# State-space tables moved from GpSimd to VectorE, and four pieces of work put in another order

## The edit

The four table passes of GpSimd go to VectorE: `m2` ahead of the weights of the short convolution, the block angles behind `v2`. Where a constant was read from a spread tile (MAGIC), it becomes an immediate of `tensor_scalar`, and the two passes that added and subtracted it for the block angles become one. The complex coefficients are computed in levels: only the last instruction of a level is linked, and four more scratch tiles are used. `turn_back(0)` and `gate(0)` stand behind group 7. The table of the reciprocal square root is loaded ahead of the squares.

```diff
--- before.py
+++ after.py
@@ -286,6 +286,7 @@
         def act_norm(act, k, rms):
             if k in (3, 4):
                 act.wait_ge(pv_done, UG if k == 3 else UG + UL)
+            act.preload_act_table_set(RSQRT)
             for c in range(NCH):
                 if rms:
                     if k == 2:
@@ -296,7 +297,6 @@
                     act.wait_ge(dev_ready, ln_index[k] * NCH + c + 1)
                 act.activation(sq[:, tok(c)], X[:, tok(c)] if rms else dev[:, tok(c)], ACT.Square)\
                     .then_inc(square_ready, 1)
-            act.preload_act_table_set(RSQRT)
             for c in range(NCH):
                 act.wait_ge(var_ready, NCH * k + c + 1)
                 link(act, act.activation(y0[:, tok(c)], bank[4 + c][:, :], ACT.Abs_reciprocal_sqrt,
@@ -358,7 +358,6 @@
 
         h_in, weights_in, d_in, w_conv_ready = (sem(n) for n in ("h_in", "w_in_in", "d_skip_in", "w_conv_ready"))
         xz_ready, xz_out, xq_ready = sem("xz_ready"), sem("xz_out"), sem("xq_ready")
-        rates_ready = sem("rates_ready")
         turns_ready = sem("turns_ready")
         mag_arg, block_turns = sem("mag_arg"), sem("block_turns")
         kpad_clear, rho_ready = sem("kpad_clear"), sem("rho_ready")
@@ -484,15 +483,6 @@
                         ins.then_inc(out_ready, 1)
 
         def pool_ssm(pool):
-            pool.wait_ge(consts_in, 16)
-            pool.wait_ge(rates_ready, 1)
-            pool.tensor_tensor(m2, spread(A2, 2, Q + 1), spread(const(K_LROW, Q + 1), 1, 64), MUL).then_inc(mag_arg, 1)
-            magic = spread(const(K_MAGIC, NJ), 1, 64)
-            pool.wait_ge(turns_ready, 1)
-            link(pool, pool.tensor_tensor(sin_j, spread(FR2, 2, NJ), spread(const(K_JROW, NJ), 1, 64), MUL))
-            link(pool, pool.tensor_tensor(cos_j, sin_j, magic, ADD))
-            link(pool, pool.tensor_tensor(cos_j, cos_j, magic, SUB))
-            pool.tensor_tensor(sin_j, sin_j, cos_j, SUB).then_inc(block_turns, 1)
             pool.wait_ge(xy_ready, 1)
             for k in range(NG):
 
@@ -607,19 +597,22 @@
             dve.wait_ge(par_in, 16)
             exact_exp(dve, t1, ldt, dt2, None, (small[:, 24], small[:, 26], small[:, 27]), small[:, 25].bitcast(i32))
             link(dve, dve.tensor_tensor(W2, dt2, aim, MUL))
-            dve.tensor_tensor(A2, dt2, are, MUL).then_inc(rates_ready, 1)
-            dve.wait_ge(rates_ready, 1)
+            link(dve, dve.tensor_tensor(A2, dt2, are, MUL))
+            to_turns(dve, FR2, W2, t1).then_inc(turns_ready, 1)
+            dve.wait_ge(consts_in, 16)
+            dve.tensor_tensor(m2, spread(A2, 2, Q + 1), spread(const(K_LROW, Q + 1), 1, 64), MUL).then_inc(mag_arg, 1)
             dve.wait_ge(weights_in, 32)
             dve.tensor_tensor(w_conv, conv_row, spread(w_in[:, 0:DIN], 1, 4), MUL).then_inc(w_conv_ready, 1)
-            to_turns(dve, FR2, W2, t1).then_inc(turns_ready, 1)
             dve.wait_ge(turns_ready, 1)
-            dve.wait_ge(consts_in, 16)
-            lrow, magic = (spread(const(at, Q + 1), 1, 32) for at in (K_LROW, K_MAGIC))
+            lrow = spread(const(K_LROW, Q + 1), 1, 32)
             for h in range(2):
                 c = slice(32 * h, 32 * h + 32)
                 link(dve, dve.tensor_tensor(v2[:, c], spread(FR2[:, c], 2, Q + 1), lrow, MUL))
-                link(dve, dve.scalar_tensor_tensor(s2[:, c], v2[:, c], fixed(P_QUARTER), magic, ADD, ADD))
+                link(dve, dve.tensor_scalar(s2[:, c], v2[:, c], fixed(P_QUARTER), MAGIC, ADD, ADD))
                 dve.scalar_tensor_tensor(v2[:, c], s2[:, c], MAGIC, v2[:, c], SUB, SUB).then_inc(turns_ready, 1)
+            link(dve, dve.tensor_tensor(sin_j, spread(FR2, 2, NJ), spread(const(K_JROW, NJ), 1, 64), MUL))
+            link(dve, dve.tensor_scalar(cos_j, sin_j, MAGIC, MAGIC, ADD, SUB))
+            dve.tensor_tensor(sin_j, sin_j, cos_j, SUB).then_inc(block_turns, 1)
             link(dve, dve.tensor_tensor(scaled_rates[:, 0], A2, fixed(P_ONE, 64), MUL))
             link(dve, dve.tensor_tensor(scaled_rates[:, 1], A2, fixed(P_Q, 64), MUL))
             exact_exp(dve, scaled_rates, scaled_rates, ex2, em2, (exp_tmp[0], exp_tmp[1], small[:, 12:14]),
@@ -638,28 +631,29 @@
                     dve.wait_ge(xz_out, NCH)
                     dve.transpose(xq[:, 0].rearrange("p b c -> p (b c)"), u[:, 0, :]).then_inc(xq_ready, 1)
 
-            link(dve, dve.scalar_tensor_tensor(t1, SH2, -2.0, SH2, MUL, MUL))
-            link(dve, dve.tensor_tensor(t1, t1, EA, MUL))
-            link(dve, dve.tensor_tensor(NR, t1, EM1, ADD))
-            link(dve, dve.tensor_tensor(NI, EA, SN2, MUL))
-            link(dve, dve.tensor_tensor(t1, are, are, MUL))
+            dve.scalar_tensor_tensor(NR, SH2, -2.0, SH2, MUL, MUL)
+            dve.tensor_tensor(NI, EA, SN2, MUL)
+            dve.tensor_tensor(t1, are, are, MUL)
             link(dve, dve.tensor_tensor(t2, aim, aim, MUL))
+            dve.tensor_tensor(NR, NR, EA, MUL)
             link(dve, dve.tensor_tensor(t1, t1, t2, ADD))
-            link(dve, dve.reciprocal(t3, t1))
-
-            def cmul(re, im, ar, ai, br, bi, conj):
-
-                link(dve, dve.tensor_tensor(t1, ar, br, MUL))
-                link(dve, dve.tensor_tensor(t2, ai, bi, MUL))
-                link(dve, dve.tensor_tensor(re, t1, t2, ADD if conj else SUB))
-                link(dve, dve.tensor_tensor(t1, ai, br, MUL))
-                link(dve, dve.tensor_tensor(t2, ar, bi, MUL))
-                link(dve, dve.tensor_tensor(im, t1, t2, SUB if conj else ADD))
-
-            cmul(DBR, DBI, NR, NI, are, aim, True)
-            link(dve, dve.tensor_tensor(DBR, DBR, t3, MUL))
+            dve.reciprocal(t3, t1)
+            link(dve, dve.tensor_tensor(NR, NR, EM1, ADD))
+            r1, r2, r3, r4 = (small[:, n] for n in (22, 23, 24, 25))
+            dve.tensor_tensor(r1, NR, are, MUL)
+            dve.tensor_tensor(r2, NI, aim, MUL)
+            dve.tensor_tensor(r3, NI, are, MUL)
+            link(dve, dve.tensor_tensor(r4, NR, aim, MUL))
+            dve.tensor_tensor(DBR, r1, r2, ADD)
+            link(dve, dve.tensor_tensor(DBI, r3, r4, SUB))
+            dve.tensor_tensor(DBR, DBR, t3, MUL)
             link(dve, dve.tensor_tensor(DBI, DBI, t3, MUL))
-            cmul(CR, CI, DBR, DBI, cre, cim, False)
+            dve.tensor_tensor(r1, DBR, cre, MUL)
+            dve.tensor_tensor(r2, DBI, cim, MUL)
+            dve.tensor_tensor(r3, DBI, cre, MUL)
+            link(dve, dve.tensor_tensor(r4, DBR, cim, MUL))
+            dve.tensor_tensor(CR, r1, r2, SUB)
+            link(dve, dve.tensor_tensor(CI, r3, r4, ADD))
             dve.tensor_tensor(p1, CR, fixed(P_RE, 64), MUL)
             link(dve, dve.tensor_tensor(p2, CI, fixed(P_IM, 64), MUL))
 
@@ -717,10 +711,8 @@
                     dve.wait_ge(f_ready, 2)
                     dve.wait_ge(xz_out, MH * NCH)
                     dve.transpose(xq[:, 1].rearrange("p b c -> p (b c)"), u[:, 1, :]).then_inc(xq_ready, 1)
-                if k == 5:
-                    turn_back(0)
-                if k == 6:
-                    gate(0)
+            turn_back(0)
+            gate(0)
             turn_back(1)
             gate(1)
             dve.wait_ge(first_in, 16)
```

## The program it belongs to

```python
def _L0_attn_ref(hidden_states, in_proj_w, conv_w, conv_b, out_proj_w, log_dt, A_re, A_im, C_re, C_im, D_skip):
    xz = einsum('bld,ed->bel', hidden_states, in_proj_w)
    x, z = split(xz, 2, axis=1)
    x = silu(conv1d_4_taps(x, conv_w) + conv_b)
    dt = exp(log_dt)[:, None]
    A = A_re + 1j * A_im
    C = C_re + 1j * C_im
    dtA = dt * A
    dB = (exp(dtA) - 1.0) / A
    vand = exp(dtA[:, :, None] * arange(L))
    K = 2.0 * real(einsum('hn,hnl->hl', C * dB, vand))
    y = causal_convolution(x, K) + D_skip * x
    return einsum('bel,de->bld', y * silu(z), out_proj_w)

x = layernorm(x + _L0_attn_ref(x, ...))
x = layernorm(x + _L0_ffn_ref(x, ...))          # 64 experts, top 8
x = layernorm(x + _L1_attn_ref(x, ...))         # two attentions, each behind an rmsnorm
x = layernorm(x + _L1_ffn_ref(x, ...))          # 8 experts, top 1
```

## The kernel as it stood

| | |
|---|---|
| time, median of 3 runs | 821.27 us (820.28 to 823.19) |
| the profiled execution's own time | 823.19 us |
| its span in the trace | 821.3 us |
| busy: TensorE, VectorE, ScalarE, GpSimd | 621.0, 522.7, 414.3, 157.6 us |
| chain that ended last, by engine | PE 47%, DVE 29%, ACT 7%, issue 7%, DMA 4%, POOL 3% |
| 12.60 to 42.70 us: busy TensorE, VectorE, GpSimd | 29.95, 29.21, 20.94 us of 30.10 |
| 42.70 to 70.00 us: busy TensorE, VectorE, GpSimd | 9.82, 26.23, 3.22 us of 27.30 |

### Profiler output for the unedited kernel

How to read it: one execution, slowest core, us unless ns; L and a number is a source line. 1 busy time by engine, 2 the same in 40 slices (tenths; PEclk the granted TensorE clock), 3 DMA queues, 4 the chain that set the end, 5 groups by cost and what they waited for, 6 DMA issues and landing times.

```text
span 821.3 us, 12080 instructions
## 1 busy us (share of the span) xinstructions
PE 621.0 (76%) x4620; PEld 350.7 (43%) x4620; DVE 522.7 (64%) x968; ACT 414.3 (50%) x576; POOL 157.6 (19%) x147
## 2 busy tenths in 40 slices
PE   3936995865999999695899989934779947038991
PEld 1423774454787877222222222201423315037770
DVE  7999999589687767668453455135834566104775
ACT  2361110343577776735899989933546615103330
POOL 5710010339001000303000000002210000542654
PEclk9977997958899999867799999976979977559996
DMA  5004300200000000604610000000264100161530
GB/s 180 0 1 58 105 4 3 116 0 1 0 1 2 1 0 1 250 1 153 204 54 1 14 23 17 1 26 0 77 209 125 54 26 0 58 200 53 178 110 32
DMA packets 32425, 48.01 MB, mean 58 GB/s; under 512 B 13479, under 2 KB 18537, under 8 KB 31561
## 3 DMA queue, kind: packets, MB, share of 16 engines
q1 hardware_dynamic: 28737, 36.35, 14.0%
q0 software_dynamic: 3632, 10.90, 4.0%
HBM read 34.70 MB, written 10.34 MB: 55 GB/s over the span
## 4 chain that ended last, share of the span: by engine, by line
PE 47%; DVE 29%; ACT 7%; issue 7%; DMA 4%; POOL 3%; SPq 3%; POOLq 0%; ACTq 0%; DVEq 0%
PE banks L1312 7%; PE banks L1293 6%; PE banks L237 4%; ACT work L1345 4%; PE banks L238 4%; PE banks L239 4%; PE banks L1475 4%; DVE work L309 3%; PE banks L1485 3%; PE banks L1289 2%; DVE work L308 2%; PE banks L822 2%; POOL x_sorted L1564 2%; SPq L1094 1%; PE banks L279 1%
## 5 line engine op out<-in xcount | busy, mean ns | idle before, releaser
L1345 ACT ACTIVATE work<-banks 128x1024 f32<-128x1024 f32 (+2 forms) x192 | 173.4, 952 | 35.7 <-PE banks L1293 34.4
L1293 PE MATMUL banks<-half 32*128 32x512 f32 (+2 forms) x384 | 89.5, 490 | 14.6 <-POOL half L1038 6.7
L1312 PE MATMUL banks<-work,arena 128*32 128x512 f32 (+2 forms) x768 | 97.2, 579 | 2.6 <-DVE work L1382 2.1
L1293 PEld LDWEIGHTS banks<-half 32*128 32x128 f32 x384 | 35.7, 186 | 110.9 <-ACT work L1345 83.5
L1382 DVE TENSOR_TENSOR work<-work,cst 128x1024 f32<-128x1024 f32 x32 | 38.2, 1223 | 65.5 <-ACT work L1345 65.5
L899 ACT ACTIVATE arena<-banks,w_m_b 128x512 f32<-128x512 f32 x80 | 55.2, 690 | 44.9 <-PE banks L239 44.9
L237 PE MATMUL banks<-half 128*128 128x512 f32 x160 | 67.3, 421 | 4.0 <-ACT half L903 2.0
L238 PE MATMUL banks<-half 128*128 128x512 f32 x160 | 65.0, 406 | 0.0
L239 PE MATMUL banks<-half 128*128 128x512 f32 x160 | 64.8, 405 | 0.0
L960 DVE TENSOR_TENSOR arena<-arena,banks 128x512 f32<-128x512 f32 x64 | 44.0, 688 | 25.7 <-ACT arena L899 24.3
L883 DVE TENSOR_TENSOR half<-arena,half 128x512 fp32r<-128x512 f32 x74 | 52.8, 719 | 3.6 <-ACT half L909 2.2
(11 more groups left out here) (265 smaller groups left out, 1225.7 us busy)
## 6 DMA issues: line engine op xcount, KB each, us to landing
half<-q_parts SPq DMA_DIRECT2D x32, 256.0 KB, 3.9
q_parts<-half SPq DMA_DIRECT2D x16, 256.0 KB, 4.0
arena<-arena SPq DMA_DIRECT2D x64, 64.0 KB, 2.1
arena<-in_rope SPq DMA_DIRECT2D x2, 1536.0 KB, 8.5
half<-k_parts SPq DMA_DIRECT2D x16, 128.0 KB, 3.0
x_sorted<-in_empty SPq DMA_DIRECT2D x1, 1950.0 KB, 14.3
arena<-x_sorted SPq DMA_DIRECT2D x15, 130.0 KB, 3.8
w_m_w<-in_m_w SPq DMA_DIRECT2D x1, 1280.0 KB
```

Of the source, the lines that this page charges most:

```text
L1293: ins = pe.matmul(bank[kv][:, 0:4 * w].rearrange("p (h q) -> p h q", h=4), k_rows[n][r, b, k0:k0 + 128], q_rows[r, b, :, q0:q0 + w], start ...
L1312: ins = pe.matmul(bank[4 + o % 2][32 * kv:32 * kv + 32, 0:4 * w], vt[n][:, tile, kv, :], p[:, kv % 2 * CH:kv % 2 * CH + 4 * w], start=(kt ...
L1345: act.activation(p, two[hp][:, :, 0:4 * w], ACT.Exp, scale=HD ** -0.5).then_inc(exp_done, 1)
```

## Measured

New time over old: 0.9684, so faster.

The changed kernel takes 794.39 us, the median of 4 runs (793.35 to 796.36), against 820.78 us of the kernel before (4 runs, 820.28 to 823.19). That is a ratio of 0.9684 with a 95% interval of 0.9666 to 0.9703, or 26.4 us less by the medians.

The account below looks back on a forecast made before the run. VectorE was taken as the limit while the tables are built. Savings of 13.5 (tables and levels) + 4.3 (turn and gate) + 6 (table loads) = 24 us, less a little, gave 798 us, 8 times in 10 between 793 and 804 us.

Parts of the forecast that it names:

- The tables: While the tables are built: second exponential reached between 24.3 and 26.6 us instead of 37.55 us, about 12 us saved.
- the passes taken over: GpSimd's four table passes, on VectorE: over 2112 and 3 x 2048 elements, 2.3 and 6.6 us at the same rate.
- passes that are slowed: VectorE's table passes over 1056 elements: 1.26 us alone, 5.58 us while GpSimd runs; four of six slowed.
- The slower way that the prediction named: Table stage: VectorE's passes slow by themselves, some 43 us cost against about 12 gained, 852 us; slower end's chance 0.02.
- The unlinked levels: Complex coefficients: small instructions follow at 0.14 instead of 0.26 us, saving about 1.5 us more.
- Turn and gate: First half's, moved behind the last scan group: they fall into VectorE's 4.30 us wait for last outputs; 4.3 us saved.
- The table loads: All five normalisations: each load stands on the chain for 1.28 us, ScalarE is idle ahead of the squares; 6 us saved.
- The deduction: Taken from the 24 us sum: a little off for what the later stages may not pass on.

## Review

### Why the prediction was right

The kernel fell from 820.78 to 794.39 us; 798 us were forecast, with 793 to 804 us as the range. The main cause is that VectorE no longer waits for GpSimd while the tables are built. With the tables alone moved to VectorE the kernel took 807.77 us against 821.11 us, 13.3 us less. With the whole change, and GpSimd making passes of the old shapes into memory that nobody reads, it took 812.5 us, 18.1 us more than the changed kernel, and the second exponential started 15.45 us later.

- **The tables.** The prediction said that VectorE's queue would reach the second exponential between 24.3 and 26.6 us instead of 37.55 us, the lower end if the passes with an immediate were quicker. It came at 24.75 us, and those passes took 0.77 us against 1.25 us. The traces give the sum. Before, five of VectorE's passes took 4.39 to 5.58 us, which is 3.2, 3.3, 4.2, 4.3 and 4.2 us longer than passes of their kind take alone (1.22 to 1.26 us), 19.2 us in all, and one wait of 0.65 us for a DMA is gone too. VectorE pays about 8.1 us for the four passes that it takes over (2.27 + 2.32 + 1.26 + 2.21 us from start to start), and two passes that take 0.77 us with an immediate instead of 1.26 us give 1.0 us. 19.2 + 0.65 + 1.0 - 8.1 = 12.8 us, which is what the traces show. For the passes taken over the prediction counted 2.3 and 6.6 us "at the same rate"; by the 1.17 us from start to start that 1056 elements take in the trace before, they are 2.3 and 6.8 us, and they took 2.27 and 5.79 us, because one of the three later ones is quick (1.26 us).
- **How GpSimd held VectorE up.** The prediction spoke of passes that are slowed. The size was right, the picture was not. In the kernel with GpSimd passes that nobody needs, each blocked VectorE pass ended about its own length after the GpSimd pass in front of it (1.09, 1.11, 0.57 and 1.11 us), so it had stood still and then run at full speed. Those four were 15.4 us longer than alone, and they account for the second exponential starting 15.45 us later. The kernel before shows the same: a pass that VectorE began at 19.91 us ended at 25.36 us, 1.11 us after GpSimd's pass that ended at 24.25 us. This agrees with the Trainium skill's page "SBUF — State Buffer", "Who interferes with whom", which says that the two engines share a port pair by an exclusive lock held for the whole instruction. The slower way that the prediction named, VectorE's passes being slow by themselves, is refuted.
- **The unlinked levels.** The prediction gave 1.5 us to linking the small instructions for the complex coefficients less often. They took 6.40 us linked and 4.59 us in levels, so 1.8 us within that stage.
- **Turn and gate.** Forecast 4.3 us for the first half's turn and gate, since behind the last scan group they fall into VectorE's wait for the last outputs. Moved alone in the kernel before they gave 3.4 us (1.6 to 5.4 us). Put back alone in the changed kernel they cost 7.4 us; 4.4 us of that are the later start of the output projection. In the profiled executions, 9.1 us apart, the rest is a lower TensorE clock in that projection (9.14 us at 0.77 against 7.26 us at 1.00 for the same matmuls), a load near the end that is 1.7 us longer, and about 1 us elsewhere. The order of turn and gate is not shown to cause these: the kernel before has that order and its projection ran at 1.00 (7.11 us), and the load took 3.87 to 6.48 us across the traces of all kernels.
- **The table loads.** Forecast 6 us for five loads of 1.28 us, since ScalarE is idle ahead of the squares. Moved alone in the kernel before they gave 6.1 us (3.5 to 6.9 us). Put behind the squares again in the changed kernel they cost 9.2 us, in four runs that scatter over 7.6 us (3.9 to 12.6 us by the interval); in the profiled one, 1.5 us of that stood ahead of the first normalisation, where the kernel has no such load yet.
- **The deduction.** The prediction took a little off for what later stages might not pass on. No such loss shows. Singly measured, the parts are 13.3 + 6.1 + 3.4 us, with 1.8 us for the levels 24.6 us; together they gave 26.4 us. The 1.8 us between lie within the intervals of the single terms. One candidate shows in the traces and falls: the stretch from the first to the third scan group took 18.60 us after against 19.45 us before, and in it the four last matmuls for the taps took 1.88 instead of 2.83 us. But with turn and gate moved alone, where the tables are made as before, it was 18.62 us with 1.88 us for those matmuls, and in the changed kernel with the table loads put back, 19.24 us with 2.57 us. So it does not follow from where the tables are made, and the 1.8 us stay without a cause, or are none.

### What to carry to other kernels

That GpSimd is idle does not make work on it free: while the tables were built, VectorE stood still until GpSimd's instruction in front had ended, however short VectorE's own instruction was. Look for one VectorE line whose duration is 1.25 us at one time and 5.5 us at another, see what GpSimd ran then, and compare the time for which VectorE stands still (here 19 us) with what it would pay to do the work itself (here 8 us). Work that is needed late, and loads whose time is known in advance, belong in a wait that stands on the chain already: two such moves gave 3.4 and 6.1 us here.

### What the runs showed of the hardware

- VectorE and GpSimd took turns by whole instructions, in either order: where VectorE's pass over 2112 elements came first, it kept its 2.35 us and GpSimd's pass took 5.79 us instead of 3.80 us. A `tensor_scalar` with one tensor from SBUF was held up like the passes with two (4.90 us instead of 0.77 us).
- Both kernels still have such turns in the first normalisation, where GpSimd prepares weights. These are lines of the kernel after:

```profile
145.12 1.07 POOL L231 CAST half<-X 128x512 fp32r<-128x512 f32 x1
145.76 0.98 DVE L326 SCALAR_TENSOR_TENSOR X<-work 128x512 f32<-128x512 f32 x1
146.27 1.59 POOL L232 TENSOR_TENSOR half<-X,half 128x512 fp32r<-128x512 f32 x1
146.66 0.68 DVE L308 SCALAR_TENSOR_TENSOR work<-banks,work 128x512 f32<-128x512 f32 x1
```

L326, the last VectorE pass of a chunk, takes 0.69 us when GpSimd is not in its way, 0.98 us here behind GpSimd's cast, and up to 1.64 us in the kernel before. L308, which has one of its two tensors in PSUM (`banks`), ran its 0.68 us in the middle of GpSimd's instruction and was not stopped.
- Small VectorE instructions of 64 elements follow one another after 0.13 to 0.14 us when nothing waits between them, and after 0.26 us when each waits for the one before.
- Matmuls of the output projection took 9.14 or 7.26 us for the same work. Ahead of the longer one, TensorE's granted clock was 0.50 (the level of 1.2 GHz) for 4.9 us of small matmuls and idle time; ahead of the shorter one it was 0.67 on average over 4.2 us, and in the kernel before, where the matmuls took 7.11 us, 0.60 over 4.3 us. Why only the first of these had a slow projection is not shown.
- Single executions scatter by more than these terms: 12 runs of one kernel lay between 812.95 and 824.0 us, and with them, against 20 runs of the kernel before, a term of 3.4 us had an interval of 1.6 to 5.4 us.
